# Later gates for the gathered pairs, a mix by TensorE for the last six batches, and router steps moved by a slot

## The chip, the cores and the metric

One Trainium2 chip, one core of it. The metric is the device time of one execution of the whole program in microseconds. Lower is better.

## The reference

One decoder layer on 16 batches of 128 tokens of width 128, in float32: self attention with 16 heads of 64 and rotary embedding, a cross attention over a context of 128 tokens, and a mixture of 8 experts, each followed by a residual and a layer norm. The part that the change touches most:

```python
logits = (x @ gate_w + gate_b) / TEMP
topk_vals, topk_idx = jax.lax.top_k(logits, 2)
gate_probs = softmax(where(keep, logits, -inf))
h = gelu(einsum('bsd,edf->bsef', x, w1) + b1)         # 8 experts, F = 512
expert_out = einsum('bsef,efd->bsed', h, w2) + b2
out = einsum('bse,bsed->bsd', gate_probs, expert_out)
out = (out - mu) / sqrt(var + EPS) * ln_g + ln_b
...
x = _layernorm(x + out)
```

Only the two chosen experts of a token have a gate that is not zero, and the kernel computes only those.

## The kernel before

The program has one hand-written order of work for each engine; the engines meet by semaphores. Queues are in order: an instruction that waits holds up all that is behind it on its engine.

**Attention.** A loop over b from -3 to 18 (turns, iteration) is a software pipeline: in turn b an engine works on the scores of batch b, the values of batch b - 1, the cross attention of b - 2 and the router of b - 3. Each turn has four slots, 0 to 3, named (b, slot) below. ScalarE does the exps, VectorE the row maxima (row_max) and reciprocals, GpSimd the normalisation of the probabilities, the rotation and the square roots of the norms.

**Router.** From the logits of a batch (logits_copy) VectorE takes the two best experts. The 16 batches are cut into five parts (ROUTED: 0 to 4, 5 to 7, 8 and 9, 10 to 12, 13 to 15). For each part VectorE marks the experts (mark_experts), adds the marks (add_marks) and sums over the batches before in 3, 2, 2, 2 and 2 steps (sum_step); TensorE makes the ranks from that (ranks), and VectorE the row of each token in a buffer in memory that is sorted by expert (take_ranks, pick_rows, make_rows). GpSimd scatters the tokens to these rows, two indirect DMAs a batch (scatter, at the slots of SCATTER_AT). The first ten batches form group 0, the last six group 1. count_tiles, place_tiles and list_tiles turn the counts of a group into its list of tiles.

**Expert tiles.** 46 tiles of 128 rows of one expert, 27 of group 0 and 19 of group 1. For tile u the synchronising queue loads its rows (x_in, a ring of 8) and the expert's first matrix (w1_in, a ring of 6), TensorE transposes the rows two tiles ahead (turn_tile), makes the hidden layer (hidden) and the output (expert_out), ScalarE applies gelu, VectorE adds the bias (y_out), and GpSimd sends the rows to the tokens' places in memory (send, a ring of 6). Tiles 0 to 11 lie in slots of turns 16 to 18 of the attention loop; a plain loop over u follows. There the last batch's router steps stand at fixed tiles (LATE = 12), scatters of the last part at tiles 15 to 17, the shifts of x_all by the last bias (shift) at tiles 27 and 29.

**Mix and last norms.** A set is two batches; there are eight. For each, the queue loads the two experts' rows of its tokens (pair, 256 KB), ScalarE scales the first by its gate (gate_first), VectorE adds the second times its gate (mix), then moments and the scaled deviation (centre), the residual and again moments (add_residual), and the last norm (last_norm), and a store. Sets 0 to 4 belong to group 0. Sets 0 to 3 are worked in the tile loop, beginning at tiles 32, 35, 38 and 41 (MIX_AT), with square roots on GpSimd; their pairs are loaded after the loads of tiles 37 to 40 (PAIRS_AFTER), the fifth after that of tile 41. Sets 4 to 7 come after the loop, with roots on ScalarE (deviation) and inversions on VectorE (invert). Sets 5 to 7 need all 46 tiles.

## Time and profile before

| | us |
|---|---|
| median of 3 runs | 437.26 |
| lowest and highest | 435.51, 437.9 |
| the profiled execution | 437.25 |
| its span, first to last instruction | 435.4 |
| TensorE busy in the span | 387.9 (89%) |
| VectorE, ScalarE, GpSimd busy | 303.6, 298.6, 289.9 |

The median is the number to compare with. The profiled execution is one of the program's runs with the profiler on; its own time is 1.85 us more than its span, and all durations come from it. Busy shares over the whole span say little here, as the program has stages with different limits; the rows below are therefore of short stretches and of single engines.

### The profile page before, as it was taken

The page shows a single profiled execution, that of the slowest core. Times are in us where ns is not written, and L with a number is a line of the kernel's source. Part 1 is how long each engine was busy: PE and PEld are TensorE (multiplying, and loading weights), DVE is VectorE, ACT ScalarE, POOL GpSimd, SP SyncE. Part 2 cuts the span into 40 slices and gives each one's busy share as a digit, 9 for nine tenths or more (in the row PEclk, how much of TensorE's full clock was granted, in tenths as well). Part 3 has the DMA queues.
Part 4 walks back from the last instruction along what each step waited for, and adds up shares of the span by engine and source line. Part 5 has one row for each costly group of instructions (what it writes and reads, how often), then busy time and mean ns, then how long its engine had stood idle before and what let it go on. Part 6 is the DMA issues. An engine that isn't in the chain of part 4 may idle for free.

```text
span 435.4 us, 10673 instructions
## 1 busy us (share of the span) xinstructions
PE 387.9 (89%) x3057; PEld 340.6 (78%) x3057; DVE 303.6 (70%) x1026; ACT 298.6 (69%) x1070; POOL 289.9 (67%) x372
## 2 busy tenths in 40 slices
PE   3999999999999999999999999996899999969800
PEld 1678888888888888888887888875888999969700
DVE  5677787888888878888789878865153342337877
ACT  5477667768677688777886777676588777748720
POOL 3886677576756776669987788765166778737700
PEclk9999999999999999999999999997799999989965
DMA  7999500000000000000100001004555875888131
GB/s 226 306 411 354 155 2 14 1 13 14 2 13 14 2 14 0 14 14 14 31 20 28 13 14 34 8 31 134 144 150 164 232 203 141 234 238 256 47 108 36
DMA packets 34012, 41.93 MB, mean 96 GB/s; under 512 B 4386, under 2 KB 22852, under 8 KB 33956
## 3 DMA queue, kind: packets, MB, share of 16 engines
q1 hardware_dynamic: 31264, 35.92, 27.8%
q0 software_dynamic: 2496, 5.25, 3.4%
q8 instruction: 27, 0.44, 0.4%
q14 instruction: 29, 0.24, 0.2%
q10 hardware_dynamic: 196, 0.08, 0.1%
HBM read 25.89 MB, written 15.34 MB: 95 GB/s over the span
## 4 chain that ended last, share of the span: by engine, by line
PE 71%; DVE 8%; DMA 7%; ACT 5%; issue 4%; POOL 4%; SPq 1%; DVEq 0%; ACTq 0%; POOLq 0%
PE ps L1236 13%; PE ps L1300 8%; PE ps L1244 7%; PE ps L1312 7%; PE ps L1256 6%; PE ps L1401 6%; PE ps L1212 5%; PE ps L1189 4%; PE ps L1191 4%; PE ps L1190 4%; DMA x_in<-x_slots 2%; ACT probs L543 2%; DMA y_pair<-y_tokens 2%; PE ps L1290 1%; DVE sums L859 1%
## 5 line engine op out<-in xcount | busy, mean ns | idle before, releaser
L543 ACT ACTIVATE probs<-ps,negmax 128x128 f32<-128x128 f32 x256 | 90.6, 379 | 6.2 <-DVE negmax L803 6.1
L1236 PE MATMUL ps<-rotT 64*128 64x128 f32 x512 | 73.9, 285 | 0.6 <-ACT rotT L560 0.5
L1236 PEld LDWEIGHTS ps<-rotT 64*128 64x128 f32 x512 | 61.7, 187 | 13.8 <-issue 6.8
L550 ACT ACTIVATE probsT<-ps 128x512 f32<-128x512 f32 x64 | 38.3, 598 | 49.4 <-PE ps L1244 49.4
L509 ACT ACTIVATE g_sb<-ps,vec_cols 128x128 f32<-128x128 f32 x184 | 57.2, 364 | 21.0 <-PE ps L1300 19.9
L705 POOL DMA_INDIRECT y_tokens<-y_out,y_to x46 | 45.4, 986 | 34.5 <-DVE y_out L951 28.9
L690 POOL TENSOR_TENSOR probs<-probs,rden 128x512 f32<-128x512 f32 x64 | 66.6, 1041 | 1.7 <-DVE rden L808 1.4
L1300 PE MATMUL ps<-xT,w_in 128*128 128x128 f32 x368 | 58.8, 285 | 2.0 <-ACT g_sb L509 2.0
L685 POOL TENSOR_TENSOR rot<-rope_cos,rope_sin 128x256 f32<-128x256 f32 x64 | 46.5, 726 | 18.8 <-DVE rope_sin L798 18.4
L1312 PE MATMUL ps<-w_sb,g_sb 128*128 x368 | 57.5, 280 | 0.0
L543 ACT ACTIVATION_READ_ACCUMULATOR probs<-ps,negmax 128x1 f32 x256 | 56.5, 221 | 0.0
L1300 PEld LDWEIGHTS ps<-xT,w_in 128*128 128x128 f32 x368 | 51.0, 201 | 2.5 <-issue 2.5
L1312 PEld LDWEIGHTS ps<-w_sb,g_sb 128*128 128x128 f32 x368 | 50.0, 197 | 0.2 <-issue 0.2
L803 DVE TENSOR_REDUCE negmax<-ps 128x4 f32<-128x512 f32 x64 | 43.7, 683 | 8.2 <-PE ps L1236 8.2
L1189 PE MATMUL ps<-wqkv_hi,xn_hi 128*128 128x512 f32 x96 | 44.7, 466 | 2.3 <-POOL xn_lo L737 1.5
L686 POOL TENSOR_TENSOR rot<-rope_cos,rope_sin 128x256 f32<-128x256 f32 x64 | 46.7, 730 | 0.0
L798 DVE TENSOR_TENSOR rope_cos<-ps,ropes 128x512 f32<-128x512 f32 x64 | 43.4, 678 | 4.3 <-PE ps L1191 4.1
L260 POOL TENSOR_TENSOR norm_rstd<-norm_veps,half 128x1 f32<-128x1 f32 (+1 forms) x36 | 20.6, 572 | 36.6 <-DVE norm_veps L254 36.5
L950 DVE TENSOR_TENSOR y_to<-x_in,routes 128x1 uint32<-128x1 f32 x46 | 8.7, 189 | 50.0 <-PE ps L1312 48.4
L798 DVE TENSOR_TENSOR rope_sin<-ps,ropes 128x512 f32<-128x512 f32 x64 | 43.4, 678 | 0.0
L1244 PE MATMUL ps<-ident,probs 128*128 128x128 f32 x256 | 42.5, 289 | 0.6 <-POOL probs L690 0.6
L560 ACT ACTIVATE rotT<-ps 128x512 f32<-128x512 f32 x64 | 38.0, 594 | 6.1 <-PE ps L1212 6.1
(134 smaller groups left out, 826.0 us busy)
## 6 DMA issues: line engine op xcount, KB each, us to landing
w_in<-in_L_ffn_w_dram SPq DMA_DIRECT2D x46, 256.0 KB
x_slots<-zeros SPq DMA_DIRECT2D x8, 680.0 KB, 8.7
x_slots<-zeros SPq DMA_DIRECT2D x8, 408.0 KB, 7.9
x_in<-x_slots SPq DMA_DIRECT2D x46, 68.0 KB, 3.0
y_pair<-y_tokens SPq DMA_DIRECT2D x8, 256.0 KB, 4.4
w_sb<-in_L_attn_w_qkv_dram SPq DMA_DIRECT2D x6, 256.0 KB, 4.5
ctx_in<-in_ctx_dram SPq DMA_DIRECT2D x16, 64.0 KB, 1.8
ctxT_in<-in_ctx_t_dram SPq DMA_DIRECT2D x16, 64.0 KB, 2.0
```

The costliest lines, as they stand in the source:

```text
L509: ins = act.activation(g_sb[:, u % 2, f, :], h_ps[which][:, j * SLOTS:(j + 1) * SLOTS], ACT.Gelu, bias=vec_cols[:, bass.ds(e * FT + (2 + f ...
L543: e = act.activation(probs[:, t, h, :], score_ps[t % 2][:, h * N:(h + 1) * N], ACT.Exp, bias=negmax[:, t, h:h + 1], accum_out=den[:, t, h: ...
L685: pool.tensor_tensor(o[:, :, 0, :], co[:, :, 0, :], si[:, :, 1, :], ALU.add)
L686: pool.tensor_tensor(o[:, :, 1, :], co[:, :, 1, :], si[:, :, 0, :], ALU.add).then_inc(s_rot, 1)
L690: pool.tensor_tensor(probs[:, t, :, :], probs[:, t, :, :], rden[:, t, :].unsqueeze(2).to_broadcast([128, 4, N]), ALU.mult).then_inc(s_prob ...
L705: pool.indirect_dma_start(out=y_tokens, out_offset=bass.IndirectOffsetOnAxis(ap=y_to[:, n, :], axis=0), in_=y_out[:, n, :], in_offset=None ...
L798: ins = dve.tensor_tensor(dst[:, c % 2, :].rearrange("p (h j) -> p h j", j=HD), p, table, ALU.mult)
L1189: pe.matmul(proj_ps[c % 2], xn_hi[:, r, :], wqkv_hi[:, c, :], start=True, stop=False)
L1236: ins = pe.matmul(score_ps[t % 2][:, j * N:(j + 1) * N], rotT[rows_, r, 0, pair, :], rotT[rows_, r, 1, pair, :], start=True, stop=True)
L1244: ins = pe.transpose(probsT_ps[:, j * N:(j + 1) * N], probs[:, t, j, :], ident[:, :])
L1300: ins = pe.matmul(h_ps[which][:, j * SLOTS:(j + 1) * SLOTS], w1_in[:, n, f * 128:(f + 1) * 128], xT[:, u % 3, :], start=True, stop=True)
L1312: ins = pe.matmul(oe_ps[u % 2], g_sb[:, u % 2, f, :], w2_sb[:, bass.ds(e * F + f * D, D)], start=(f == 0), stop=(f == FT - 1))
```

## The change

- Router: sum step 0 of a part stands in the slot of add_marks, the other steps one slot sooner; logits_copy in slot 3 of the turn of its router matmul, not in slot 0 of the next. Batches 8 and 9 are scattered in slots (14,3) and (15,0), not (15,0) and (15,1). In the tile loop the last part is marked at tile 12, its ranks come after TensorE's tile 13, not 14 (take_ranks stays at VectorE's tile 14), its scatters stand at tiles 14 to 16.
- Shifts at tiles 22 and 24, not 27 and 29.
- Pairs of sets 0 to 4 are loaded after the loads of tiles 33 to 37, and for the first of them the queue waits, as before, for the scatters of all of tiles 0 to 26. Their mixes begin at tiles 31, 34, 37, 40 and 43.
- The last six batches: at tiles 27 to 32 ScalarE and GpSimd each write a diagonal matrix with a gate (ident times the gate of each token) for one batch, into the space of probs. After the loop TensorE mixes by four matmuls a set into banks of PSUM, from which centre reads. gate_first and mix of these sets are gone.
- The last norms of sets 5 and 6 are made by ScalarE as z2 * rstd + shift, with shift = - mean * rstd from VectorE (shift_of).
- The semaphores of the five parts are one for all, with counts that go on (CHOICE).

```diff
+        mix_ps = [ps[:, 2, 0:WIDE * D], ps[:, 6, 0:WIDE * D], ps[:, 7, 0:WIDE * D]]
+        diag = probs[:, 0:3, :, :].rearrange("p q (n j) t -> p (q n) j t", j=2)
...
@@ scalar
+            def last_norm(k):
+                n0, n1 = SETS[k]
+                at = k % Z_RING * WIDE
+                act.wait_ge(s_shift_3, k - FIRST_SETS + 1)
+                for i in range(WIDE):
+                    ins = act.activation(res[:, n0 + i, :], z2[:, k % Z_RING, i, :], ACT.Identity,
+                                         bias=shift_3[:, at + i:at + i + 1], scale=norm_3.rstd[:, at + i:at + i + 1])
+                ins.then_inc(s_res_act, 1)
...
+                if DIAGONALS_FROM <= u < DIAGONALS_FROM + B - GROUPS[1][0]:
+                    n = GROUPS[1][0] + u - DIAGONALS_FROM
+                    act.wait_ge(s_gsteps[1], 3)
+                    act.wait_ge(s_probsT, 4 * B)
+                    act.activation(diag[:, n - GROUPS[1][0], 0, :], ident[:, :], ACT.Copy,
+                                   scale=pair_g[:, 2, n:n + 1]).then_inc(s_diag[0], 1)
...
-            gate_first(FIRST_SETS - 1)
-            norm_f.deviation(act, FIRST_SETS, WIDE, (FIRST_SETS - 1) % Z_RING * WIDE)
-            norm_3.deviation(act, FIRST_SETS, WIDE, (FIRST_SETS - 1) % Z_RING * WIDE)
             for k in range(FIRST_SETS, len(SETS)):
-                gate_first(k)
-            for norm in (norm_f, norm_3):
-                for k in range(FIRST_SETS, len(SETS)):
-                    norm.deviation(act, k + 1, WIDE, k % Z_RING * WIDE)
+                norm_f.deviation(act, k + 1, WIDE, k % Z_RING * WIDE)
+            for k in range(FIRST_SETS, len(SETS)):
+                norm_3.deviation(act, k + 1, WIDE, k % Z_RING * WIDE)
+                if FIRST_SETS < k:
+                    last_norm(k - 1)
@@ gpsimd
-                if LATE + 3 <= u < LATE + 3 + B - ROUTED[4][0]:
-                    n = ROUTED[4][0] + u - LATE - 3
+                if LATE + 2 <= u < LATE + 2 + B - ROUTED[4][0]:
+                    n = ROUTED[4][0] + u - LATE - 2
                     scatter(4, n, 0)
                     scatter(4, n, 1)
...
+                    pool.tensor_scalar(diag[:, n - GROUPS[1][0], 1, :], ident[:, :], pair_g[:, 3, n:n + 1], None,
+                                       ALU.mult).then_inc(s_diag[1], 1)
@@ vector
                     if (b, slot) == (first, 3):
                         add_marks(c)
+                        sum_step(c, 0)
                     if (b, slot) == (first + 1, 0):
-                        sum_step(c, 0)
-                    if (b, slot) == (first + 1, 1):
                         for step in range(1, SUMS[c][2]):
                             sum_step(c, step)
...
-                if t.has(-4) and b <= B:
-                    logits_copy(b - 4)
...
-                if b >= B:
+                if t.has(-3):
                     logits_copy(b - 3)
...
+                else:
+                    dve.wait_ge(s_mixed_pe, k - FIRST_SETS + 1)
+                    mixed = [mix_ps[k - FIRST_SETS][:, i * D:(i + 1) * D] for i in range(WIDE)]
...
                     find_experts(B - 1)
+                    mark_experts(4)
                 if u == LATE + 1:
-                    mark_experts(4)
                     add_marks(4)
...
+            def shift_of(k):
+                at = k % Z_RING * WIDE
+                dve.wait_ge(norm_3.s_rstd, k + 1)
+                dve.scalar_tensor_tensor(shift_3[:, at:at + WIDE], norm_3.mv[:, at:at + WIDE, 0], -1.0,
+                                         norm_3.rstd[:, at:at + WIDE], ALU.mult, ALU.mult).then_inc(s_shift_3, 1)
+
+            last_norm(FIRST_SETS - 1)
             for k in range(FIRST_SETS, len(SETS)):
-                mix(k)
                 centre(k)
             for k in range(FIRST_SETS, len(SETS)):
                 invert(norm_f, k)
                 add_residual(k)
-            for k in range(FIRST_SETS, len(SETS)):
-                invert(norm_3, k)
-                last_norm(k)
+                if FIRST_SETS < k:
+                    invert(norm_3, k - 1)
+                    shift_of(k - 1)
+            k = len(SETS) - 1
+            invert(norm_3, k)
+            last_norm(k)
@@ tensor
-                if u == LATE + 2:
+                if u == LATE + 1:
                     ranks(4)
+            pe.wait_ge(s_rsteps, 3 * 4 + 1)
+            pe.wait_ge(s_diag[0], B - GROUPS[1][0])
+            pe.wait_ge(s_diag[1], B - GROUPS[1][0])
+            for k in range(FIRST_SETS, len(SETS)):
+                pe.wait_ge(s_paired[k], 16)
+                for i, n in enumerate(range(*SETS[k])):
+                    place = mix_ps[k - FIRST_SETS][:, i * D:(i + 1) * D]
+                    pe.matmul(place, diag[:, n - GROUPS[1][0], 0, :], y_pair[:, n, 0, :], start=True, stop=False)
+                    ins = pe.matmul(place, diag[:, n - GROUPS[1][0], 1, :], y_pair[:, n, 1, :], start=False, stop=True)
+                ins.then_inc(s_mixed_pe, 1)
...
-              (15, 0): [(2, 8, 0), (2, 8, 1)], (15, 1): [(2, 9, 0), (2, 9, 1)],
+              (14, 3): [(2, 8, 0), (2, 8, 1)], (15, 0): [(2, 9, 0), (2, 9, 1)],
...
-SHIFT_AT = 27
-PAIRS_AFTER = 37
+SHIFT_AT = 22
+PAIRS_AFTER = 33
-MIX_AT = {0: 32, 1: 35, 2: 38, 3: 41}
+MIX_AT = {0: 31, 1: 34, 2: 37, 3: 40, 4: 43}
+DIAGONALS_FROM = 27
```

## Rows read from the trace of the kernel before

**Rows 1.** Busy time by stretch: start and end, length, each engine, PEclk, DMA share, GB/s

```profile
240.00:260.00 20.00, 20.00 (x159) 17.37 (x159) 16.13 (x51) 14.89 (x54) 15.86 (x22) 1.00 0.05 15
...
340.00:360.00 20.00, 20.00 (x182) 20.00 (x181) 8.69 (x49) 14.74 (x53) 15.01 (x16) 1.00 0.75 211
...
420.00:436.00 16.00, 0.00 (x0) 0.00 (x0) 12.30 (x65) 2.07 (x9) 0.00 (x0) 0.50 0.12 37
```

**Rows 2.** The same for two short stretches

```profile
300.00:310.00 10.00, 8.00 (x44) 7.37 (x45) 2.33 (x6) 4.20 (x10) 3.00 (x3) 0.51 0.67 179
390.00:392.00 2.00, 2.00 (x11) 2.00 (x10) 1.10 (x5) 0.96 (x4) 0.51 (x2) 0.50 0.99 283
```

**Rows 3.** Timelines of VectorE and GpSimd, 267 to 274: start, length, instruction, idle before

```profile
267.39 0.15 DVE L859 TENSOR_TENSOR sums<-sums 128x24 f32<-128x24 f32 x1
...
271.19 2.52 DVE L859 TENSOR_TENSOR sums<-sums 128x24 f32<-128x24 f32 x1
...
272.62 1.04 POOL L690 TENSOR_TENSOR probs<-probs,rden 128x512 f32<-128x512 f32 x1
```

**Rows 4.** Timeline of TensorE in the attention stage, 224 to 274

```profile
227.30 0.46 PE L1360 MATMUL ps<-ctx_in,cprobsT 128*128 128x128 f32 x2 [0.60 <-DVE logits L823]
...
236.88 0.59 PE L1280 MATMUL ps<-hot,earlier 128*128 128x24 f32 x4 [0.64 <-DVE sums L859]
...
273.86 0.59 PE L1280 MATMUL ps<-hot,earlier 128*128 128x16 f32 x4 [0.81 <-DVE sums L859]
```

**Rows 5.** Timelines of VectorE, GpSimd, the synchronising queue and TensorE, 282 to 307

```profile
282.85 0.17 DVE L888 CAST rows<-row_f 128x4 uint32<-128x4 f32 x1
...
292.85 0.95 POOL L675 DMA_INDIRECT x_slots<-x_all,rows  x1 [0.30 <-issue]
...
296.60 0.36 SPq L440 DMA_DIRECT2D x_in<-x_slots  x1
...
301.04 0.47 PE L1290 MATMUL ps<-ident,x_in 128*128 128x128 f32 x1 [2.20 <-DMA x_in<-x_slots]
...
305.46 1.97 PE L1256 MATMUL ps<-probsT,v_sb 128*64 128x128 f32 x16 [0.96 <-ACT probsT L550]
```

**Rows 6.** Timelines around ranks(4) and the loads of tiles 27 and 28

```profile
343.43 0.27 PE L1290 MATMUL ps<-ident,x_in 128*128 128x128 f32 x1
...
344.69 0.42 DVE L859 TENSOR_TENSOR sums<-sums 128x32 f32<-128x32 f32 x2
...
362.53 0.33 SPq L440 DMA_DIRECT2D x_in<-x_slots  x1
...
367.59 0.33 PE L1290 MATMUL ps<-ident,x_in 128*128 128x128 f32 x1 [0.40 <-DMA x_in<-x_slots]
```

**Rows 7.** GpSimd's scatter of tile 26 and first shift, the chain's first pair, TensorE behind it

```profile
372.01 0.96 POOL L705 DMA_INDIRECT y_tokens<-y_out,y_to  x1 [0.30 <-issue]
...
374.26 1.01 POOL L698 TENSOR_TENSOR x_all<-x_all,ffnb_bc 128x384 f32<-128x384 f32 x1
...
381.83 4.50 DMA y_pair<-y_tokens
...
387.42 0.30 PE L1290 MATMUL ps<-ident,x_in 128*128 128x128 f32 x1 [3.65 <-ACT xT L503]
```

**Rows 8.** The last scatter on GpSimd, and VectorE in the tail

```profile
413.78 0.96 POOL L705 DMA_INDIRECT y_tokens<-y_out,y_to  x1 [0.30 <-issue]
...
419.64 0.61 DVE L1086 SCALAR_TENSOR_TENSOR z<-y_pair,pair_g,z 128x128 f32<-128x128 f32 x2 [1.61 <-ACT z L634]
...
421.70 0.60 DVE L1086 SCALAR_TENSOR_TENSOR z<-y_pair,pair_g,z 128x128 f32<-128x128 f32 x2
...
427.71 0.61 DVE L1105 SCALAR_TENSOR_TENSOR z<-z,norm_f_rstd,x_all 128x128 f32<-128x128 f32 x2
...
429.43 0.61 DVE L1105 SCALAR_TENSOR_TENSOR z<-z,norm_f_rstd,x_all 128x128 f32<-128x128 f32 x2
...
432.58 0.60 DVE L1116 TENSOR_SCALAR y_pair<-z,norm_mv,norm_rstd 128x128 f32<-128x128 f32 x2
```

68 lines of the change are left out of this document (38 added, 30 removed).

## The prediction

> **What bounds the kernel now.** I read the busy time in stretches first [rows 1]. From 240 to 260 us, in the attention stage, and from 340 to 360 us, in the expert tiles, TensorE is busy 20.00 of 20 us; after 420 us it does nothing and VectorE is busy 12.30 of 16 us, so the last stage belongs to VectorE. A gain can only come from four places: holes in TensorE's work during attention, the hand-over from attention to the expert tiles, holes in the tiles, and the tail. The short stretches [rows 2] show a second price: after a hole the granted clock is 0.51 (the 1.2 GHz level) between 300 and 310 us, and 0.50 from 390 to 392 us. A hole costs its length and then some slow work. The timelines of single engines and the chain that ended last show who makes each hole; the parts below take them in order of time. Times are in the clock of the profile before.
>
> **Attention: sums and logits sooner.** The prefix sums of the router (sum_step) are VectorE additions of 24 to 40 columns. The one in slot 0 takes 0.15 us, the one in slot 1 takes 2.52 us, and it ends as GpSimd's run of three operations ends [rows 3]. TensorE's ranks wait for it: holes of 0.64 and 0.81 us by the record, 0.80 and 0.97 us counted from the end of the matmul before. The logits copy behind row_max keeps the cross matmul waiting 0.60 us [rows 4], at two other batches less. The change puts step 0 in slot 3, the rest in slot 0 and the copy one slot sooner. With slot 1 empty of sums the two rank holes (1.8) and the copy's holes (about 0.8) go: 2.6 us. Against this, the first part has three steps, so its step 2 now stands in slot 0 behind the short one, where GpSimd's rotation begins; one such hold of up to 2.5 us, of which TensorE felt 0.97 last time. I charge 0.4. Taken: -2.2, bounds -0.4 and -2.9.
> The hold fits a rule of the Trainium skill, GPSIMD Engine Reference, section 1 (Specifications): GpSimd shares its SBUF interfaces with VectorE, in contention with VectorE instructions that have two SBUF inputs. The row agrees, with 2.52 us against 0.15 us. The rule speaks against the change, since the moved sums keep two SBUF inputs and meet GpSimd's operations elsewhere; by it alone this part would give the copy's 0.8 and no more (a rival below).
>
> **Hand-over.** Batches 8 and 9 are scattered by GpSimd in slots (15,0) and (15,1); the last of the four issues is at 292.85 us, the load of the first tile follows at 296.60, TensorE transposes the second tile at 301.04 after an idle 2.20 us, and the values of the last batch start at 305.46 [rows 5]. Their rows are ready at 283.0 already. Moved to (14,3) and (15,0), the first pair of scatters waits in GpSimd's queue some 2 us for these rows, and what is queued behind it is the normalisation of the quad before and then TensorE's transposes of it. With two issues of 1.26 us that normalisation is 4.3 us late, TensorE's transpose 0.9 us late, which is covered: in this batch TensorE waits for the exps anyway. The second pair is issued at about 288.4 and 289.7 and lands by 292.0 instead of 295.1. The tile list is ready at 291.8, so the synchronising queue starts 3.1 us sooner, the tiles land before TensorE asks for them (298.1), and the values start at about 302.6 instead of 305.46: -2.9, bounds -1.0 and -3.2. The low clock of 300 to 310 us [rows 2] covered 8 us of matmuls, which can be worth up to 2.5 us once the chain through ScalarE is counted. A hole of 1.8 us remains before the values, near the 2.2 us one after which the clock fell, so I take only -0.8, bounds 0 and -2.5.
>
> **Ranks of the last part, one tile sooner.** ranks(4) now comes after tile 13, and VectorE makes its sums only after tile 13 as well. In the profile VectorE's sums of 0.42 us begin at 344.69 and end at 345.1, 1.5 us after TensorE ends that tile (343.6, behind the transpose issued at 343.43) [rows 6]; marking moves ahead, which saves 0.2. TensorE now stands 1.3 us where it never stood. take_ranks stays in VectorE's tile 14, so the rows are no earlier: 349.0 instead of 347.3. GpSimd scatters them from tile 14 on instead of 15; its last issue comes about 0.6 us sooner, so the load of tile 27 leaves at 361.9 instead of 362.53. In the profile this load is the late one: tiles 27 to 30 cost TensorE 1.4 us over four tiles, by waits of 0.40 us and the like [rows 6]. As TensorE is 1.3 us later and the loads 0.6 us earlier, these waits go. Net -0.1, bounds +1.3 and -1.4.
>
> **Pairs sooner, gates later.** In the profile the first pair is loaded at 381.83, behind the load of tile 37, lands after 4.5 us, and ScalarE, standing at its gate, holds up TensorE for 3.65 us [rows 7]; the slow stretch after it [rows 2] takes 2.2 more, so 5.9 us are lost between tiles 32 and 36. Now the pair stands behind the load of tile 33 and waits for the scatter of tile 26. That one is in GpSimd's queue at 372.01, but this queue is full from tile 15 to 27: two shifts of 1.01 us with their gaps (2.5) have been put in front of it, and its start is 0.6 later, so it is issued at about 375.1 and lands at 377.4. Only then leaves the pair, and the load of tile 34 behind it at 379.6, to land at 382.5. TensorE wants it at 379.9. So a new hole of about 2.7 us opens one tile before the old one, made by the synchronising queue instead of ScalarE, and then each load with a pair takes 2.2 us against 1.9 us for a tile: 36 starts at 391.4 with a full clock, 392.4 with a low one, against 393.5. The six diagonals on ScalarE (0.35 us each by the gating row's kind) and on GpSimd (0.45) lie in gaps. Taken -0.9; bounds +1.5 (hole as long as before, and low clock) and -4.5.
>
> **Tail.** At the end of the tiles VectorE sets the pace; with the mix of the fifth pair inside the loop and the last norm of the fourth gone before tile 44, the last scatter, at 413.78 before, comes 0.8 us sooner beyond the rest. Then three pairs: VectorE takes 2.06 us a pair for mix and centre (419.64 to 421.70), 1.72 for the residual (427.71 to 429.43), 0.71 for the last norm, and ends at 433.18 [rows 8]. Mixing moves to TensorE: four matmuls a pair, which at the low clock take about 1.0 us once, in place of ScalarE's gate and the first mix: -0.2. Two further mixes of 0.53 leave VectorE: -1.1. Two last norms leave (-1.2 with their starts), two shift_of with two inversions come: +0.8. PSUM operands add 0.1. Sum of the tail: 0.8 + 0.2 + 1.1 + 1.2 - 0.8 - 0.1 = 2.4, bounds -1.2 and -3.2.
>
> **Sum.** -2.2 - 2.9 - 0.8 - 0.1 - 0.9 - 2.4 = -9.3. The profiled execution took 437.25 us (span 435.4), the median of the three runs is 437.26, so both give 428.0.
>
> **Rivals.**
> A, the scatters do not bring the hand-over forward: GpSimd's queue, blocked for the rows, delays the exps' chain, or the tile list is later than 291.8. For it: several operations stand behind a blocked head of the queue. Against: VectorE's chain of row_max and exps has no operation that waits for the late normalisation. 428.0 + 3.7 = 431.7.
> B, the shared interface holds the sums at their new places too, so the rank holes stay (+1.4) and the pair stage loses as much as before (+0.9): 430.3.
> C, GpSimd catches up sooner than I count and the pair lands in time, so most of the 5.9 goes: 428.0 - 4 = 424.0.
> D, slower than before: the hole of tile 32 brings TensorE to the low clock and the small waits of the loads that follow keep it there to tile 45. By [rows 1, 2] TensorE starts 9.1 matmuls a microsecond in the tiles and 5.5 at the low clock, so a tile of 17 takes 3.1 instead of 1.9 us, 1.2 more; 14 tiles cost 17 us: 445. It decides from 8 slow tiles on. Against it: after the longer hole before, the clock was back within about 3 us.
> E, the gains are all hidden by another chain: 437.
>
> **Chances.** Forecast 0.62, A 0.13, B 0.10, C 0.08, D 0.04, E 0.03. Two executions of this kernel can differ by 0.5%, which is about what a measurement can tell from no change. Faster by more than that (under 435.1): 0.93; within 0.5%: 0.03; slower: 0.04. The range takes in the forecast's bounds, A and B and reaches towards C: 424.5 to 432.5.
>
> **What the profile would show.** The sums in slot 0 at 0.15 to 0.2 us, no hole at the ranks of batches 12 and 14, one possible at batch 9. Four scatters landed by the time the tile list is ready, the first values without the 2.20 us hole. One hole of 1.3 us before ranks(4) in tile 13. The pair's load behind a wait for tile 26's scatter, then a wait of TensorE for a tile's rows, not for ScalarE. In the tail no GpSimd, VectorE done some 2.4 us closer to the last tile. The forecast is wrong if GpSimd's queue is emptier than I count (then C), or if the low clock lasts (then D).

## The result and the profile after

The changed kernel takes 431.9 us (median of 4 runs, 429.0 to 432.3) beside 437.6 of the kernel before on the same chip. The ratio is 0.9885, with a 95% interval of 0.985 to 0.9921: about 5.0 us faster, where 9.3 was forecast. 431.9 lies in the stated range, 424.5 to 432.5, near its slow end, and is 3.9 us above the forecast. The profiled execution took 432.27 us with a span of 430.5, against 437.25 and 435.4.

The busy shares of the stretches that answer to [rows 1, 2] come first (columns as there). The last two rows are the low-clock stretches of before.

```profile
240.00:260.00 20.00, 20.00 (x158) 17.31 (x156) 16.68 (x47) 16.30 (x63) 15.51 (x20) 1.00 0.05 15
340.00:360.00 20.00, 20.00 (x180) 20.00 (x181) 6.87 (x36) 14.04 (x50) 14.26 (x15) 1.00 0.60 176
420.00:436.00 16.00, 0.00 (x0) 0.00 (x0) 6.92 (x41) 2.57 (x8) 0.00 (x0) 0.64 0.09 25
300.00:310.00 10.00, 8.13 (x63) 7.62 (x64) 1.98 (x13) 5.98 (x15) 2.32 (x4) 0.83 0.56 151
390.00:392.00 2.00, 2.00 (x21) 2.00 (x20) 1.73 (x7) 1.52 (x7) 1.78 (x3) 1.00 0.74 240
```

To find where the time went I cut each trace at events that every kernel has: VectorE's first row maximum of batch 0 and of batch 15, its outputs of tiles (y_out), TensorE's transposes of tiles 33 and 45 (T33, T45), and the end of the span. All numbers are read from the timelines of VectorE and TensorE.

| stretch, us | before | after | difference | forecast |
|---|---|---|---|---|
| start to batch 0 | 19.74 | 20.44 | +0.70 | 0 |
| batch 0 to batch 15 | 263.19 | 258.81 | -4.38 | -2.2 |
| batch 15 to y_out of tile 0 | 28.30 | 26.77 | -1.53 | -2.9, and -0.8 for the clock |
| y_out 0 to 13 | 32.64 | 32.75 | +0.11 | 0 |
| y_out 13 to 31 (ranks, loads) | 36.38 | 36.91 | +0.53 | -0.1 |
| T33 to T45 (pair stage) | 28.67 | 28.00 | -0.67 | -0.9 |
| T45 to y_out of tile 45 | 6.29 | 6.79 | +0.50 | -0.8 |
| y_out 45 to the end | 22.57 | 22.32 | -0.25 | -1.6 |

From y_out 31 to T33 is the same in both, -2.33 us (T33 lies ahead of y_out 31), so the sum of the differences is -4.99, the difference of the spans (435.45 and 430.46). The attention stage and the hand-over gave the forecast 5.9 us, though not from the parts that were forecast; the tiles and the tail, forecast at -3.4, gave +0.22. The +0.70 at the start can't be put down to the change: the three profiles built on the kernel before have 19.74 to 20.33 there, the fifteen built on the changed one 19.45 to 21.34.

In attention the sums are short now. VectorE's timeline of the changed kernel:

```profile
172.06 0.97 DVE L889 TENSOR_TENSOR sums<-sums 128x40 f32<-128x40 f32 x1
...
226.46 0.33 DVE L889 TENSOR_TENSOR sums<-sums 128x32 f32<-128x32 f32 x1
229.61 0.16 DVE L889 TENSOR_TENSOR sums<-sums 128x32 f32<-128x32 f32 x1
...
261.68 0.33 DVE L889 TENSOR_TENSOR sums<-sums 128x24 f32<-128x24 f32 x1
264.82 0.15 DVE L889 TENSOR_TENSOR sums<-sums 128x24 f32<-128x24 f32 x1
```

The two long sums of before, 2.36 us at 234.37 and 2.52 at 271.19 [rows 3], are gone. The longest is step 0 of batch 8, 0.97 us, and the turn from batch 8 to 9 is 1.01 us longer and the next 1.01 shorter.

The hand-over and the ranks, in the timelines of the synchronising queue and TensorE:

```profile
291.31 0.36 SPq L447 DMA_DIRECT2D x_in<-x_slots  x1
```

```profile
297.09 0.30 PE L1324 MATMUL ps<-ident,x_in 128*128 128x128 f32 x1 [0.46 <-ACT xT L513]
301.01 1.62 PE L1290 MATMUL ps<-probsT,v_sb 128*64 128x128 f32 x16 [2.00 <-ACT probsT L560]
...
339.89 0.62 PE L1314 MATMUL ps<-hot,earlier 128*128 128x24 f32 x4 [1.40 <-DVE sums L889]
...
377.27 0.33 PE L1324 MATMUL ps<-ident,x_in 128*128 128x128 f32 x1 [1.86 <-DMA x_in<-x_slots]
...
384.22 0.33 PE L1324 MATMUL ps<-ident,x_in 128*128 128x128 f32 x1 [2.69 <-DMA x_in<-x_slots]
```

The first load leaves 5.3 us sooner than in [rows 5], but 3.7 us of that are the sooner row maximum of batch 15 (279.25 for 282.93): counted from there it leaves 1.6 us sooner, and the last values start 0.8 us sooner (21.76 us behind it for 22.53). TensorE no longer waits for tile 1's rows; it waits 2.00 us for probsT, 0.96 before. VectorE and GpSimd show why so little came of it. The first step of the tile list on VectorE, before and after, and GpSimd beside it after:

```profile
285.95 0.34 DVE L906 TENSOR_TENSOR past<-routes,ends 1x216 f32<-1x216 f32 x1
```

```profile
282.68 2.11 DVE L936 TENSOR_TENSOR past<-routes,ends 1x216 f32<-1x216 f32 x1
```

```profile
281.98 1.05 POOL L714 TENSOR_TENSOR probs<-probs,rden 128x512 f32<-128x512 f32 x1
282.98 0.57 POOL L263 TENSOR_TENSOR norm_rstd<-norm_veps,half 128x1 f32<-128x1 f32 x1
283.53 1.03 POOL L714 TENSOR_TENSOR probs<-probs,rden 128x512 f32<-128x512 f32 x1
```

GpSimd had stood 2.04 us for the rows of batch 8, so three of its operations follow one another here, and the step ends 0.2 us behind them. It is the pattern of the held sum of before [rows 3], at another instruction. Behind it the tile list (8.90 us after batch 15's row maximum before, 10.64 now) and the exps of batch 15 come 1.7 us later.

The forecast hole at the ranks is there (1.40). In the pair stage there are two waits for rows, not one. The queue and GpSimd show the first:

```profile
368.23 0.33 SPq L447 DMA_DIRECT2D x_in<-x_slots  x1
368.76 0.33 SPq L449 DMA_DIRECT2D w_in<-in_L_ffn_w_dram  x1
372.97 0.39 SPq L460 DMA_DIRECT2D y_pair<-y_tokens  x1
374.18 0.34 SPq L447 DMA_DIRECT2D x_in<-x_slots  x1
```

```profile
363.79 1.01 POOL L722 TENSOR_TENSOR x_all<-x_all,ffnb_bc 128x384 f32<-128x384 f32 x1
...
367.24 1.01 POOL L722 TENSOR_TENSOR x_all<-x_all,ffnb_bc 128x384 f32<-128x384 f32 x1
...
369.70 0.96 POOL L729 DMA_INDIRECT y_tokens<-y_out,y_to  x1 [0.30 <-issue]
```

The scatter of tile 26 is issued at 369.70, behind both shifts; the queue stands from 369.1 to 372.97 until it has landed.

The tail, on VectorE, the queue, TensorE and ScalarE (it answers to [rows 8]):

```profile
408.14 0.28 DVE L981 TENSOR_TENSOR y_out<-ps,b_bc 128x128 f32<-128x128 f32 x1
...
416.73 0.49 DVE L251 BATCH_NORM_STATS2 norm_f_stats<-ps 128x6 f32<-128x128 f32 x2 [4.89 <-PE ps L1479]
...
426.95 0.60 DVE L1148 TENSOR_SCALAR y_pair<-z,norm_mv,norm_rstd 128x128 f32<-128x128 f32 x2
```

```profile
411.50 1.39 SPq L460 DMA_DIRECT2D y_pair<-y_tokens  x3
...
427.68 0.89 SPq L468 DMA_DIRECT2D out_dram<-y_pair  x2
```

```profile
414.65 0.77 PE L1478 MATMUL ps<-y_pair,probs 128*128 128x128 f32 x2 [7.87 <-DMA y_pair<-y_tokens]
415.21 0.63 PE L1479 MATMUL ps<-y_pair,probs 128*128 128x128 f32 x2
415.63 0.63 PE L1478 MATMUL ps<-y_pair,probs 128*128 128x128 f32 x2
416.06 0.64 PE L1479 MATMUL ps<-y_pair,probs 128*128 128x128 f32 x2
```

```profile
426.77 0.88 ACT L654 ACTIVATE y_pair<-z,shift,norm_rstd 128x128 f32<-128x128 f32 x2
```

TensorE stands 7.87 us, and then its four matmuls of the first set follow one another at 0.43 us, where the last ones of the mix, at the high clock, follow at 0.22. VectorE starts its first centre 5.23 us after the pairs are asked for (before: 416.20 to 420.29, 4.09). Its own work behind that takes 10.8 us instead of 12.9, but the span ends 2.9 us after VectorE, not 2.3: ScalarE's norm of set 6 ends at 427.65 and two stores are then issued one behind the other, the last 0.5 us after VectorE's end instead of at it.

### The profile page after: what moved, and what is told of

Read it like the earlier page. It is cut to its first block, busy times and chain, and to the rows that moved or that the text cites. A ratio compares the mean times of both kernels' runs of the same rounds, so it can differ in the third digit from the quotient of the medians.

```text
span 430.5 us, 10732 instructions
## 1 busy us (share of the span) xinstructions
PE 386.6 (90%) x3081; PEld 341.2 (79%) x3081; DVE 302.2 (70%) x1016; ACT 299.2 (70%) x1072; POOL 295.5 (69%) x380
## 4 chain that ended last, share of the span: by engine, by line
PE 74%; DVE 7%; POOL 4%; DMA 4%; issue 4%; ACT 4%; SPq 1%; ACTq 0%; DVEq 0%; POOLq 0%
PE ps L1270 15%; PE ps L1278 8%; PE ps L1290 7%; PE ps L1435 6%; PE ps L1334 6%; PE ps L1246 6%; PE ps L1346 6%; PE ps L1223 5%; PE ps L1225 5%; PE ps L1224 5%; ACT probs L553 2%; DMA x_in<-x_slots 1%; DMA y_tokens<-y_out,y_to 1%; POOL y_tokens L729 1%; PE ps L1324 1%
## 5 line engine op out<-in xcount | busy, mean ns | idle before, releaser
L729 POOL DMA_INDIRECT y_tokens<-y_out,y_to x46 | 45.9, 998 | 26.2 <-DVE y_out L981 20.8
L1334 PE MATMUL ps<-xT,w_in 128*128 128x128 f32 x368 | 56.9, 278 | 1.9 <-ACT g_sb L519 1.8
L1346 PE MATMUL ps<-w_sb,g_sb 128*128 x368 | 56.5, 277 | 0.4 <-ACT g_sb L519 0.4
L1334 PEld LDWEIGHTS ps<-xT,w_in 128*128 128x128 f32 x368 | 49.1, 194 | 2.5 <-issue 2.5
L1346 PEld LDWEIGHTS ps<-w_sb,g_sb 128*128 128x128 f32 x368 | 48.8, 194 | 0.6 <-issue 0.6
L263 POOL TENSOR_TENSOR norm_rstd<-norm_veps,half 128x1 f32<-128x1 f32 (+1 forms) x37 | 21.4, 577 | 35.3 <-DVE norm_veps L257 35.2
```

The lines of the kernel that those rows point to most:

```text
L729: pool.indirect_dma_start(out=y_tokens, out_offset=bass.IndirectOffsetOnAxis(ap=y_to[:, n, :], axis=0), in_=y_out[:, n, :], in_offset=None ...
L1334: ins = pe.matmul(h_ps[which][:, j * SLOTS:(j + 1) * SLOTS], w1_in[:, n, f * 128:(f + 1) * 128], xT[:, u % 3, :], start=True, stop=True)
L1346: ins = pe.matmul(oe_ps[u % 2], g_sb[:, u % 2, f, :], w2_sb[:, bass.ds(e * F + f * D, D)], start=(f == 0), stop=(f == FT - 1))
```

## The experiments

Each kernel ran beside the kernel before. The medians of before differ from chip to chip (434.9 to 437.6), so kernels are compared by ratio; an interval is some 0.7% wide, 3 us, and many of the questions are smaller. The stretches of the one profiled execution of each then say where. The table has all; "T" is TensorE's transpose of a tile, y its y_out, "row 15" VectorE's first row maximum of batch 15. t8's 261.0 is no effect of its edit: its granted clock was 0.83 from 20 to 40 us, where the others have the same code and 1.00.

| kernel | median us | ratio [interval] | row 0 to 15 | to y0 | y13 to y31 | T33 to T45 | T45 to y45 | y45 to end |
|---|---|---|---|---|---|---|---|---|
| before | 437.6 | 1 | 263.2 | 28.3 | 36.4 | 28.7 | 6.3 | 22.6 |
| after | 431.9 | 0.9885 [0.985, 0.9921] | 258.8 | 26.8 | 36.9 | 28.0 | 6.8 | 22.3 |
| t1_mix_back | 430.5 | 0.9875 [0.9831, 0.9918] | 258.7 | 26.8 | 37.6 | 26.6 | 6.7 | 22.5 |
| t2_norm_back | 430.3 | 0.9893 [0.9845, 0.9941] | 258.9 | 26.8 | 36.9 | 28.3 | 6.6 | 22.1 |
| t3_tail_back | 430.1 | 0.9877 [0.984, 0.9914] | 258.9 | 25.2 | 36.6 | 27.2 | 6.5 | 22.7 |
| t4_warm | 429.3 | 0.9871 [0.9831, 0.991] | 258.8 | 25.2 | 38.4 | 26.5 | 6.6 | 21.1 |
| t5_ranks_back | 428.8 | 0.985 [0.9816, 0.9883] | 258.8 | 25.0 | 36.1 | 27.4 | 6.7 | 22.7 |
| t6_set4_last | 428.4 | 0.984 [0.9809, 0.987] | 258.8 | 26.6 | 36.8 | 27.8 | 5.3 | 22.6 |
| t7_spaced | 429.3 | 0.9858 [0.9826, 0.989] | 258.9 | 25.5 | 36.8 | 25.7 | 7.3 | 22.6 |
| t8_pairs_as_before | 431.1 | 0.9905 [0.9872, 0.9938] | 261.0 | 26.6 | 37.5 | 26.2 | 7.7 | 22.5 |
| t9_fill | 429.5 | 0.9861 [0.9827, 0.9895] | 258.9 | 25.1 | 36.9 | 29.0 | 7.0 | 22.7 |
| b1_router | 431.9 | 0.9914 [0.9885, 0.9943] | 259.4 | 27.8 | 35.8 | 28.2 | 6.3 | 22.7 |
| b2_scatter | 434.0 | 0.9965 [0.9931, 0.9999] | 262.8 | 24.5 | 36.3 | 28.5 | 6.3 | 22.9 |
| s1_shift_late | 429.8 | 0.9862 [0.983, 0.9894] | 258.8 | 25.0 | 36.6 | 27.4 | 7.2 | 22.3 |
| s2_spaced_only | 429.2 | 0.9859 [0.9819, 0.9899] | 258.9 | 26.6 | 38.4 | 26.4 | 6.4 | 22.2 |
| s3_ranks_fill | 429.3 | 0.9854 [0.9821, 0.9888] | 258.8 | 25.0 | 36.8 | 27.2 | 6.6 | 22.1 |
| t10_best | 425.5 | 0.9778 [0.9744, 0.9811] | 258.9 | 25.0 | 36.2 | 24.7 | 7.0 | 21.1 |
| t11_best | 425.8 | 0.977 [0.974, 0.9801] | 258.8 | 25.1 | 36.6 | 25.7 | 6.4 | 21.4 |

**The tail: t1, t2, t3, t4.** t1 gives the mix back to ScalarE and VectorE, t2 the last norms of sets 5 and 6 to VectorE, t3 both. t1's edit:

```diff
-                    dve.wait_ge(s_mixed_pe, k - FIRST_SETS + 1)
-                    mixed = [mix_ps[k - FIRST_SETS][:, i * D:(i + 1) * D] for i in range(WIDE)]
+                dve.wait_ge(s_mixed, k + 1)
+                mixed = [z[:, k % Z_RING, i, :] for i in range(WIDE)]
...
             for k in range(FIRST_SETS, len(SETS)):
+                mix(k)
                 centre(k)
```

> The changed kernel, but sets 5 to 7 are mixed as before (ScalarE scales the first expert's rows, VectorE adds the second's), the diagonals and TensorE's mix are gone. The two last norms stay on ScalarE. Changed kernel: 431.9 us. Theory 1 (mixing by TensorE starts at the 1.2 GHz level, and what it saves on VectorE it gives away ahead of the first set): in the changed profile the first set takes from 414.65 to 416.73 before VectorE can start, 2.08 us; with the two old steps it takes 0.72 + 0.65 = 1.37 us, 0.7 sooner; two further mixes cost VectorE 0.65 each, 1.3 more: 432.5, so TensorE's mix is worth 0.6 us at most, and 0.3 of it may come back in the tile loop without diagonals: 432.2. Theory 2 (the sum on record, mixing by TensorE is worth 0.2 + 1.1 = 1.3 us): 433.2. Theory 3, the mix by TensorE costs more than it saves: below 431.5.

> The changed kernel, but the last norms of sets 5 and 6 are made by VectorE as before, in the order of before (all residuals, then all norms). TensorE's mix stays. Theory 1 (VectorE ends sooner by 1.0 us with ScalarE's help, but the end of the program does not follow, since the end stands 2.95 us behind VectorE's last instruction in the changed profile and 2.2 behind it in the one before): 431.9 to 432.3. Theory 2 (the sum on record, worth 1.2 - 0.8 = 0.4 us): 432.3, not to be told from theory 1 by the time alone, but then the end stands 2.9 us behind VectorE's last instruction again. Theory 3 (ScalarE's last norm is what the last but one store waits for, and this holds the end): 431.3.

> The changed kernel with both edits of the tail undone: mix and last norms of sets 5 to 7 by ScalarE and VectorE as before. What it loses against the changed kernel is all that the tail's two new ways are worth. Theory 1: 0.3 to 1.0 us, 432.2 to 432.9. Theory 2 (the sum on record, 1.3 + 0.4 + 0.8 for the last norm of set 4 ahead of the end, of which the first two are undone here): 433.6.

By their ratios (0.9875, 0.9893 and 0.9877, for 0.9885) none of the three can be told from the changed kernel, though the intervals don't exclude 1 us. The profiles are sharper: from y_out 45 to the end eight kernels with the new tail take 22.1 to 22.7 us, 22.44 in the mean (after, t5, t7, t8, t9, s1, s2, s3), four with the old one 22.6 to 22.9, 22.72 in the mean (before, b1, b2, t3). Both edits together are worth 0.3 us, where theory 2 had 1.7. t2 says why the norms give nothing. The end of its trace, VectorE and the queue:

```profile
427.11 0.60 DVE L1143 TENSOR_SCALAR y_pair<-z,norm_mv,norm_rstd 128x128 f32<-128x128 f32 x2
```

```profile
426.31 1.80 SPq L465 DMA_DIRECT2D out_dram<-y_pair  x3
```

From its first centre (416.10) VectorE needs 11.6 us, 0.8 more than in the changed kernel, but the span (430.0) ends 2.3 us behind it instead of 2.9, since the last store stands alone in the queue. t2's theory 1. t1, with the norms on ScalarE and the old mix, has 2.9 again.

t4 adds work on TensorE while it waits:

```diff
+            for i in range(WARM):                       # WARM = 34
+                pe.matmul(mix_ps[2][:, 0:D], ident[:, :], ident[:, :], start=True, stop=True)
             for k in range(FIRST_SETS, len(SETS)):
                 pe.wait_ge(s_paired[k], 16)
```

> The changed kernel with 34 more matmuls of ident by ident (128x128, f32) on TensorE between its last tile and its mix, into a bank that the mix then overwrites, so that TensorE works through the 7.9 us in which it waited for the last rows. Nothing else changes. Theory 1 (the mix of the first set is slow because the granted clock is at the 1.2 GHz level after the wait): its four matmuls, 2.08 us from the first to VectorE's start, take about 1.1, all behind moves up by 1.0: 430.9. Rival (the 2.08 us are the way from the rows' landing to PSUM and a semaphore, whatever the clock): 431.9.

The mix in t4, TensorE and then VectorE:

```profile
411.56 0.49 PE L1480 MATMUL ps<-y_pair,probs 128*128 128x128 f32 x2
411.88 0.39 PE L1481 MATMUL ps<-y_pair,probs 128*128 128x128 f32 x2
412.10 0.39 PE L1480 MATMUL ps<-y_pair,probs 128*128 128x128 f32 x2
412.33 0.39 PE L1481 MATMUL ps<-y_pair,probs 128*128 128x128 f32 x2
```

```profile
412.75 0.49 DVE L251 BATCH_NORM_STATS2 norm_f_stats<-ps 128x6 f32<-128x128 f32 x2 [3.64 <-PE ps L1481]
```

The matmuls follow at 0.22 us, VectorE starts 1.19 us after the first one instead of 2.08, and the stretch to the end is 21.10 us, 1.3 less than the mean. t10 and t11, with 28 such matmuls, have 21.1 and 21.4. Of the 1.3 us, 1.0 lies ahead of the first centre; for the rest, VectorE needs 11.1 to 11.4 us behind it in six of the eight, with one or two waits of 0.2 us, and 10.8 in t4. Theory 1 is borne out by the profiles; the ratio alone (0.9871) could not show it. This agrees with the Trainium skill, TensorE: Matmul & The Clock Gate, Part 1 (The HAM clock gate): the clock that the gate lets through depends on how busy the engine has been recently.

**The last outputs: t6.** Set 4 is gated, mixed and normalised behind the last tile:

```diff
-MIX_AT = {0: 31, 1: 34, 2: 37, 3: 40, 4: 43}
+MIX_AT = {0: 31, 1: 34, 2: 37, 3: 40}
...
+            mix(FIRST_SETS - 1)
+            centre(FIRST_SETS - 1)
+            add_residual(FIRST_SETS - 1)
             last_norm(FIRST_SETS - 1)
```

> The changed kernel, but all steps of set 4 (gate, mix, centre, residual, last norm) stand behind the last tile on ScalarE, VectorE and GpSimd, where these engines wait for the last pairs anyway. Theory 1 (in the changed profile VectorE's centre of set 4, 1.4 us, and its mix stand ahead of the last outputs; TensorE ends its last tile at 406.8 and the last y_out is at 408.03, so the last scatter is late by their length): last y_out, scatter and all behind 1.0 to 1.3 us sooner, 0.2 more or less for set 4 in the wait: 1.1 us off the time. Rival (the last scatter is set by TensorE and GpSimd): no change, or up to 0.5 slower where set 4 now runs into the last sets.

T45 to y_out 45 is 5.30 us, where the kernels with the same code for the other sets have 6.6 to 7.0 (after, t2, t4, t5, t9, s3), and the rest is as long as before (22.55): 1.3 us or somewhat more, theory 1. It has the lowest ratio of the single edits.

**Ranks: t5, s3.** t5 puts ranks(4) back behind tile 14 and the scatters to tiles 15 to 17; s3 keeps the hole's place but fills it.

```diff
-                if u == LATE + 1:
+                if u == LATE + 2:
                     ranks(4)
```

```diff
+                if c == 4:
+                    for i in range(6):
+                        pe.matmul(mix_ps[0][:, 0:D], ident[:, :], ident[:, :], start=True, stop=True)
                 pe.wait_ge(s_summed, c + 1)
```

> The changed kernel, but TensorE's ranks of the last part stand behind tile 14 again and the six scatters stand one tile later. Read by VectorE's outputs of the tiles (y_out): from tile 13 to tile 31 the kernel before took 36.4 us, the changed one 36.9. Theory 1 (the sooner ranks cost a hole of 1.4 to 1.6 us and the sooner scatters repay it, net near nothing, as on record): 36.9 again, the hole gone and the waits of tiles 27 to 30 back. Theory 2 (the waits for the rows of group 1 went because TensorE came later, not because of the sooner scatters; undone, both the hole and most of the waits are gone): 35.6 to 36.0, the whole 1 us faster. Rival 3 (the scatters are what the later loads hang on, worth more than the hole): above 37.5.

> The changed kernel with 6 matmuls of ident by ident on TensorE ahead of the ranks of the last part, in the hole of 1.4 us. From the y_out of tile 13 to that of tile 24 seven profiles of the changed code show 23.3 to 23.4 us with a granted clock of 1.00, one shows 24.9 with 0.73. Theory (the clock falls by chance after this hole): 23.3 again with 1.00, and in the mean over the timed runs up to 0.2 us faster, too little to be told; if the fillers delay the ranks: 23.5 or more.

In t5 y_out 13 to 24 is 21.71 us instead of 23.36, and 24 to 31 is 14.41 instead of 13.55: the hole costs 1.65, the sooner scatters repay 0.9, net 0.8 us, between theories 1 and 2. s3 has 23.34 with a clock of 1.00. But t4 and s2, which have the changed kernel's code there, have 24.9 and 25.0, with this clock in t4:

```profile
335.00:340.00 5.00, 3.66 (x30) 3.47 (x29) 1.26 (x8) 1.92 (x7) 3.10 (x4) 0.93 0.68 199
340.00:345.00 5.00, 5.00 (x35) 5.00 (x34) 2.08 (x12) 2.78 (x10) 2.42 (x3) 0.73 0.40 92
```

So in 2 of 11 profiles with this hole unfilled the clock fell behind it and cost 1.6 us more.

**The hand-over's clock: t9.** Eight matmuls of ident fill the 2.0 us ahead of the last values:

```diff
+                if (b, o) == (B - 1, 1):
+                    for i in range(8):
+                        pe.matmul(pv_ps[:, 0:128], ident[:, :], ident[:, :], start=True, stop=True)
                 pe.wait_ge(s_probsT_sb, 4 * b + 2 * o + 2)
```

> The changed kernel with 8 matmuls of ident by ident on TensorE ahead of the last values of batch 15, where it otherwise stands 2.0 us for probsT; they go into the bank that these values then overwrite. In the profiles so far of kernels with the changed hand-over, some executions have a granted clock of 0.66 from 300 to 305 us and take 26.6 to 26.8 us from the row maximum of batch 15 to the first y_out, others have 0.99 to 1.00 and take 25.0 to 25.5. Theory 1 (the hole of 2.0 us sometimes sends the clock to its lower level, and that costs 1.6 us): without the hole always about 1.00 and 25.2, and a median about 0.8 us lower. Rival (the clock falls for another reason, or the fillers delay the values): 0.66 can still come, or the stretch is longer by the fillers' excess.

First after, then t9:

```profile
300.00:305.00 5.00, 3.99 (x28) 3.66 (x29) 0.38 (x3) 1.97 (x6) 1.07 (x2) 0.66 0.68 167
```

```profile
300.00:305.00 5.00, 3.94 (x41) 3.39 (x40) 0.57 (x5) 3.11 (x9) 1.11 (x2) 1.00 0.71 203
...
375.00:380.00 5.00, 3.10 (x15) 3.10 (x16) 0.57 (x2) 0.90 (x3) 2.73 (x4) 0.53 0.88 275
```

Without fillers 6 of 12 profiles with the changed hand-over (after, t1, t2, t6, s2, and t8 from 305 us on) have the low clock there and 26.6 to 26.8 us to y_out 0; five (t3, t4, t5, s1, s3) have it high throughout and 25.0 to 25.2. The twelfth, t7, has 0.67 from 295 to 300 us, ahead of the place of the hole, and 25.5: there the clock fell without it. With fillers all three (t9, t10, t11) have 1.00 and 25.0 to 25.1. That is what theory 1 asks, but three of three could be luck, t7 speaks for the rival, and t9's ratio (0.9861) can't tell 0.8 us. t9's profile then took 29.0 us in the pair stage, with a clock of 0.53 from 375 to 380, behind a wait of 3.56 us for the rows of tile 34.

**One part alone on the kernel before: b1, b2.**

```diff
                         add_marks(c)
+                        sum_step(c, 0)
                     if (b, slot) == (first + 1, 0):
-                        sum_step(c, 0)
-                    if (b, slot) == (first + 1, 1):
                         for step in range(1, SUMS[c][2]):
```

```diff
-              (15, 0): [(2, 8, 0), (2, 8, 1)], (15, 1): [(2, 9, 0), (2, 9, 1)],
+              (14, 3): [(2, 8, 0), (2, 8, 1)], (15, 0): [(2, 9, 0), (2, 9, 1)],
```

> The kernel before with only the router's part: sum step 0 in the slot of add_marks, the others one slot sooner, the logits copy in slot 3 of its own turn. Theory 1 (as on record): 2.2 us faster, all of it ahead of batch 15. Theory 2 (GpSimd holds the sums up at their new places): 0.8 us faster.

> The kernel before with only the scatters of batches 8 and 9 in slots (14,3) and (15,0). Theory 1 (as on record): the hand-over, from the row maximum of batch 15 to the first y_out, 28.3 us before, is 2.9 us shorter less what the blocked queue costs ahead of it, and up to 1.6 more where the clock stays high; 2.9 to 4.5 us faster. Rival (without the sooner sums the rows of batches 8 and 9 are no sooner either, the queue of GpSimd stands longer and the exps' chain with it): under 1.5 us.

b1 is 3.8 us faster by its ratio, and row 0 to row 15 is 3.84 us shorter: neither theory, both too small. b2 leaves the 2.52 us sum where it was, is 0.4 us shorter up to row 15 and 3.8 us shorter in the hand-over, here with a clock of 1.00 to 310. Of the 3.8, 1.5 lies ahead of the last values (21.08 us behind row 15 for 22.53); the rest is the clock, which the profile of before had low from 300 to 310 us. By its ratio b2 is 1.5 us faster (0 to 3.0), at the edge of its rival and under theory 1. So the edit itself gives about 1.5 us, and its profile flatters it. The tile list is 1.2 us late against row 15 in b2, as two of its steps take 1.88 us for 1.15, and on time in b1: the moved scatters make the hold, and with the router's part it is longer (2.09 to 2.11 us in all 15 profiles with both). The two ratios together give 5.3 us, uncertain by some 2; the whole change gives 5.0. What is left for all other edits is too little for these intervals.

**The pair stage: t8, t7, s1, s2.** t8 has the pairs behind tiles 37 to 41, shifts at 27 and 29, mixes at 32, 35, 38, 41 and 43. t7 spaces the pairs and puts the shifts late; s1 does only the second, s2 only the first (from tile 33).

```diff
-                if PAIRS_AFTER <= u < PAIRS_AFTER + FIRST_SETS:
-                    pair(u - PAIRS_AFTER)
+                if PAIRS_AFTER <= u < PAIRS_AFTER + 2 * FIRST_SETS and (u - PAIRS_AFTER) % 2 == 0:
+                    pair((u - PAIRS_AFTER) // 2)
...
-SHIFT_AT = 22
+SHIFT_AT = 29
```

> The changed kernel with the pair stage as before: the pairs after the loads of tiles 37 to 41, shifts at 27 and 29, mixes at tiles 32, 35, 38, 41 and 43. The hole before tile 34 comes back as ScalarE's wait at its gate, 3.65 us before, and maybe the low clock behind it (2.2 us). From the y_out of tile 31 to that of tile 45: 32.6 us in the kernel before, 32.5 in the changed one, with the first three runs of this study at 30.8 to 32.5. Theory 1 (the new placing gained nothing because a second hole took the place of the low clock): 32 to 32.6, no change in the time. Theory 2 (the sum on record, 0.9 us gained): 0.9 us slower. Rival: the clock stays high after the hole, 30.5, 2 us faster.

> The changed kernel with the shifts at tiles 29 and 31 instead of 22 and 24, the pairs after the loads of tiles 34, 36, 38, 40 and 42 instead of 33 to 37, and the first mixes at tiles 32 and 34 instead of 31 and 34. In the changed profile TensorE waits 1.86 us for the rows of tile 34 (the queue stands at the first pair until tile 26 is scattered, which GpSimd does late because of the shifts) and 2.69 us for those of a later tile (five pairs and five loads in a row, one every 2.2 us, keep the DMA engines full). From the y_out of tile 31 to that of tile 45 it takes 32.5 us, 14 tiles without holes take 14 x 1.9 = 26.6. Theory 1 (both holes come from these two things): both go or shrink under 1 us in all; 4 us faster, tile 31 to 45 in 28.5. Theory 2 (only the queue's stand goes): 2 us. Rival (VectorE, which has the mixing steps of the sets in these tiles too, sets their pace): less than 1 us.

> The changed kernel with the two shifts at tiles 29 and 31 instead of 22 and 24; nothing else. Profiles of the changed code from TensorE's transpose of tile 33 to that of tile 45: 26.5 to 29.0 us (26.5, 27.8, 28.0, 28.3, 29.0), 22.7 would be without holes; 25.7 with spacing and late shifts together. Theory 1 (the queue's stand at the first pair is made by the shifts in GpSimd's queue): the wait of TensorE at tile 34 (1.2 to 2.5 us) goes, the later ones stay: about 26.0, 1 to 2 us faster. Rival (the stand is made by the sends themselves and the DMA): no change.

> The changed kernel with the pairs behind the loads of tiles 33, 35, 37, 39 and 41 instead of 33 to 37; shifts and mixes as in the changed one. Theory 1 (five pairs and five loads back to back keep the DMA engines full and make the second hole, 1.2 to 2.7 us): the first hole stays, the second goes, tile 33 to 45 in about 26.3. Rival (the second hole is the first one's backlog): it stays.

T33 to T45 without a hole is 22.7 us. With the old places it is 28.7, 28.2 and 28.5 (before, b1, b2), each time with a low clock behind ScalarE's hole, and 26.2 in t8. There a hole stands at the same place, but it is shorter (2.68 us; 3.65, 3.16 and 3.44 in the three), and the clock stays high:

```profile
384.25 0.30 PE L1324 MATMUL ps<-ident,x_in 128*128 128x128 f32 x1 [2.68 <-ACT xT L513]
```

```profile
386.00:388.00 2.00, 2.00 (x21) 2.00 (x20) 1.37 (x7) 1.59 (x6) 1.34 (x3) 1.00 0.96 291
```

With the new places and the diagonals it is 26.5 to 29.0, 27.7 in the mean of seven (after, t2, t4, t5, t6, t9, s3). Against the three with old places that is 0.7 us less, against t8 1.6 more, so what the new places are worth is within the clock's chance and not shown. t8 meets the condition of its rival: from y_out 31 to 45 it takes 30.6 us, for 32.5 in the changed kernel. Its ratio (0.9905) can't be told from that kernel's. What the six diagonals cost in the tiles was not separated; without them T33 to T45 is 26.6 and 27.2 (t1, t3).

s1 issues tile 26's scatter 1.6 us sooner against TensorE, the wait at tile 34 is gone, and one of the same size stands at tile 35; s2 turns the two waits into three short ones:

```profile
377.74 0.33 PE L1324 MATMUL ps<-ident,x_in 128*128 128x128 f32 x1 [2.67 <-DMA x_in<-x_slots]
```

```profile
376.94 0.33 PE L1324 MATMUL ps<-ident,x_in 128*128 128x128 f32 x1 [0.70 <-DMA x_in<-x_slots]
...
380.00 0.33 PE L1324 MATMUL ps<-ident,x_in 128*128 128x128 f32 x1 [0.94 <-DMA x_in<-x_slots]
...
383.14 0.33 PE L1324 MATMUL ps<-ident,x_in 128*128 128x128 f32 x1 [1.01 <-DMA x_in<-x_slots]
```

By one profile each, neither edit alone is shown to help: s2's 26.4 is next to t4's 26.5, and three short waits stand in t1 too, which spaces nothing (0.78, 0.91 and 0.92 us); s1 has 27.4, with a clock of 0.81 from 375 to 380 us. Together, with the pairs from tile 34 on and the first mix at 32, they do help: 25.7, 24.7 and 25.7 in t7, t10 and t11, all below the 26.5 to 29.0. In t7 no wait for rows of 0.5 us or more is left from tile 34 to 45, but VectorE, with a set's steps in nearly every tile, takes over. One of several such rows of TensorE:

```profile
384.89 0.71 PE L1346 MATMUL ps<-w_sb,g_sb 128*128 x4 [0.28 <-DVE y_out L981]
```

So VectorE, t7's rival, is a candidate for the rest: about 2 us gained (1.8 from y_out 31 to 45), not 4.

**What helped, together: t10, t11.** t5's, t7's, t6's, t4's and t9's edits, with mixes at 32, 35, 38 and 41 and 28 filler matmuls; t11 mixes set 3 at tile 40.

> The changed kernel with all that helped: ranks of the last part behind tile 14 and scatters a tile later (0.5 to 0.8 us by the profile), shifts at 29 and 31 with the pairs two loads apart from load 34 on and mixes at 32, 35, 38 and 41 (1.5 to 2), set 4 behind the last tile (1.2), 28 filler matmuls ahead of the mix (1.2), 8 ahead of the last values (0 or 1.6). If these add up: 4.5 to 6 us off the changed kernel, 425 by the measure at which that one has 430 to 431. Rival (VectorE and GpSimd set the pace of the tiles with mixing steps, so that holes taken out there only move): 428.

> As t10_best, with the mix of set 3 at tile 40 instead of 41. In t10_best the residual of set 3 and its last norm stand ahead of the last outputs on VectorE: from TensorE's transpose of tile 45 to the last y_out it takes 7.0 us there, 5.3 in t6_set4_last, where set 3 is mixed at tile 40. Theory: 1.0 to 1.5 us faster than t10_best, 424.3. Rival (sets 2 and 3 now stand on top of one another on VectorE and hold up the tiles before): 425.5 as t10_best, or slower.

t10 runs at 0.9778 of the kernel before, and its interval ends below that of the changed kernel: 1.1% better than it, 4.7 us, as the sum said. Its profile has no low clock before the tail, as those of t3, s3 and t11: row 0 to 15 is as in the others, then 25.0, 36.2, 24.7 and 21.1. t11 shortens T45 to y45 by 0.6 us and loses 1.0 between T33 and T45; no difference (425.8 against 425.5), its rival.

## Why the forecast was right or wrong, step by step

**Attention and hand-over, right in their sum, by luck.** Forecast -5.9 with the clock's share, found -5.9, from two steps that failed in opposite ways.

**Attention, -2.2 forecast, -4.4 found.** By b1 the router's steps give 3.8 us up to batch 15, outside the bound of -2.9. The step that failed is the price of a held sum: I took what TensorE's ranks felt of it, 0.80 and 0.97 us. But VectorE itself stood 2.4 and 2.5 us, and with it the row maxima behind it. The turn from batch 14 to 15, from one first row maximum to the next, is 19.59 us before, 17.80 in b1 and 17.31 after; the two turns from batch 12 to 14 are 1.7 us shorter in both. So a hold was worth some 1.8 us, of the order of its length, though the logits copy that moved with the sums has a part in it. Where no sum stands (batch 4 to 8) that copy gives 0.18 us a turn, 0.7 in all, and one turn is 0.4 longer.

**Hand-over, -2.9 forecast, -0.8 found.** The step that failed is "which is covered": the blocked queue of GpSimd was said to cost nothing, and the tile list to be ready at 291.8, so that the load leaves 3.1 us and the last values start 2.9 us sooner. Against batch 15's row maximum the load left 1.6 us sooner and the values 0.8, since GpSimd's late run held a step of the tile list on VectorE for 2.11 us instead of 0.34, and the list and the exps behind it came 1.7 us later.

**The clock, right in kind.** "A hole of 1.8 us remains before the values" is 2.00, and the clock fell at the values in the profile, for less long. From the values to y_out 0 it takes 5.8 us before, 5.0 after and 3.4 where the clock stays high: -0.8 in the profile, as forecast. The 0.8 is one draw, though; the two cases are 1.6 us apart.

**Ranks, wrong by 0.6 to 0.7 us.** The hole was forecast at 1.3 and costs 1.65; of the 1.4 that the loads were to repay, 0.9 came (t5).

**Pair stage, near in size by this profile, and in one place incomplete.** Forecast -0.9, found -0.7; by t8 and the spread of the profiles that size is not shown. The wait at tile 34 came for the reason given and was shorter (1.86 for 2.7), as tile 26's scatter was issued 5.5 us ahead of the time at which tile 34 was due, where I had 4.8. Not foreseen was that the loads with pairs behind it run late until a second wait of 2.69. The clock did not fall in this profile; it did in t5, s1 and t9.

**Tail, the step that failed most: forecast -2.4, found +0.25 in the profile, and about the same in the means.** Three terms of it. "The last scatter comes 0.8 us sooner": it is 0.4 to 0.5 later, because the mix and centre of set 4 now stand ahead of the last two y_out on VectorE; I counted the last norm that left, not what took its place. t6 takes them out and gains 1.3. "Four matmuls a pair, which at the low clock take about 1.0 us once: -0.2": they take 2.08 us to VectorE's start, +1.1; at the high clock of t4 the number is 1.19. I had counted four matmuls at the 5.5 a microsecond of the low clock [rows 2], but that view counts records, and each of these matmuls is two of them (x2 in its row): eight records, about 1.7 us at the 0.43 us a matmul of the rows after. "Two last norms leave: -1.2, +0.8": VectorE's work behind the first centre's start is 2.1 us shorter, more than the 1.4 forecast for mixes and norms together, but 0.65 came back between its last instruction and the end, as the two last stores met in the queue (t2).

**Rivals.** A's time, 431.7, is what was measured, and half of its mechanism came: the load does leave sooner, but GpSimd's queue, blocked for the rows, does delay the tile list and the exps. What spoke against A, that nothing in VectorE's chain waits for the late normalisation, overlooked that VectorE can be held without a semaphore. B is refuted for the sums, which all take under 1 us; a hold of that length came at the tile list instead. That GpSimd's run makes it is read from the times and from b1 and b2; the shared interface itself was not tested. C and D did not come in these profiles: every kernel but t10 lost about 3 us or more in the pair stage against 22.7, and no low clock lasted over a few tiles.

## What to carry to other kernels

Price a held instruction by the whole time its own engine stands and by what is queued there, not by the wait of one consumer. When one engine's queue is blocked, look at what its work, bunched up behind the block, then falls together with on the other engines. Work that goes to TensorE behind a long wait is to be priced at the low clock, from a matmul of the same kind, and a few filler matmuls in the wait can be worth more than the move. When steps are packed closer, list what then stands ahead of the last output of the loop; and when an engine's last work is shortened, look at whether the end of the program hangs on it or on a queue behind it.
